# Area attention: rows stacked tile by tile, a longer lead of the maxima, and half of the values loaded during the last area

## The edit

The stacked queries are copied first, each group of copies waiting only for its own tile's evacuation; the keys follow. LEAD goes from 6 to 7, so the maxima begin one slot earlier; the last QK tile of group 0 moves from slot 17 to 16, the first two value pairs and the first denominator move too. In the last group of the last area GpSimd leaves out the three adds of the last sum, and TensorE multiplies the four parts with ones directly. `va` is allocated for the whole kernel, and the attention's buffers lie inside it; the first half of the values is loaded in the last area, as soon as its values are stored. The last stage's gather buffers also lie in `va`.

```diff
+        va = sb(top, "va", [P, KC, B, PAIRS, P])
+        va0, va1 = (va[:, half, :, :, :].rearrange("p b q c -> p (b q c)") for half in range(2))
+        xin = va0[:, 0:2048].rearrange("p (k n) -> p k n", k=KC)
...
+        pr = va1.rearrange("p (m h n) -> p m h n", m=NT, h=HQ)
...
-            V_SLOT = (1, 3, 7, 8)
-            QK_SLOT = ((10, 12, 14, 17), (6, 8, 11, 14))
+            V_SLOT = (0, 2, 7, 8)
+            QK_SLOT = ((10, 12, 14, 16), (6, 8, 11, 14))
-            LEAD = 6
+            LEAD = 7
-            DEN_SLOT = (19, 5)
+            DEN_SLOT = (24, 5)
...
-                for dst, r, src, t in ((qs2, 0, qkh, 0), (ks2, 0, qkh, 1), (qs2, 2, qkh, 0), (ks2, 1, qkh, 1),
-                                       (qs2, 1, qkl, 0), (ks2, 2, qkl, 1)):
+                for dst, r, src, t in ((qs2, 0, qkh, 0), (qs2, 2, qkh, 0), (qs2, 1, qkl, 0),
+                                       (ks2, 0, qkh, 1), (ks2, 1, qkh, 1), (ks2, 2, qkl, 1)):
                     if src is qkl:
                         eng.wait_ge(s_hl, qcount(j, g, (t + 1) * CH))
+                    else:
+                        eng.wait_ge(s_qke, qcount(j, g, (t + 1) * CH))
...
-                        sp.wait_ge(s_qke, qcount(j, g, QKN))
                         stack_rows(sp, j, odd, g, heads)
...
-                        sp.wait_ge(s_ms, j * (2 * HG) + (2 * g + 2))
                         for r, src in ((96, mhi), (97, mlo)):
+                            sp.wait_ge(s_ms, j * (2 * HG) + (2 * g + (r - 95)))
...
+                        if last:
+                            sp.wait_ge(s_stk[1], NA * STK)
+                            sp.wait_ge(s_vout, 16 * HG * NA)
+                            for a in range(NA):
+                                load_v(sp, 0, a)
...
-                            for k in range(NS):
+                            for k in range(NS - 1 if g and last else NS):
...
-                        pe.wait_ge(s_add, i * (HG * ADDS) + (g * ADDS + (c + 1) * CS * (SUM - 1)))
+                        sums = [psum[:, SUM_AT[c * CS + k], :, :] for k in range(CS)]
+                        if last and g and c:
+                            sums[1:] = [pr[:, NT - SUM + m, :, :] for m in range(SUM)]
+                            pe.wait_ge(s_add, i * (HG * ADDS) + (g * ADDS + (NS - 1) * (SUM - 1)))
+                            pe.wait_ge(s_e, i * (HG * EXN) + (E0 + g * EXN + EXN))
+                        else:
+                            pe.wait_ge(s_add, i * (HG * ADDS) + (g * ADDS + (c + 1) * CS * (SUM - 1)))
...
                     block_of(0, 0)
-                    for a in range(NA):
-                        load_v(0, a)
                     block_of(0, 1)
...
-            gat = sb(st, "gat", [P, RING, 4, C])
+            gat = va0[:, 0:RING * 4 * C].rearrange("p (r q c) -> p r q c", r=RING, q=4)
```

More of the change, by code:

```diff
@@ L120, in groupnorm_table, with load_v @@
             ch.wait()
[L123 to L127, removed]
+        va = sb(top, "va", [P, KC, B, PAIRS, P])
+        va0, va1 = (va[:, half, :, :, :].rearrange("p b q c -> p (b q c)") for half in range(2))
+        xin = va0[:, 0:2048].rearrange("p (k n) -> p k n", k=KC)
+        xn = va0[:, 2048:4096].rearrange("p (k n) -> p k n", k=KC)
+        qkh = va0[:, 4096:5120].bitcast(F16).rearrange("p (t n) -> p t n", t=2)
+        qkl = va0[:, 5120:6144].bitcast(F16).rearrange("p (t n) -> p t n", t=2)
+        qs0 = va0[0:98, 6144:10240].bitcast(F16).rearrange("p (g h n) -> p g h n", g=HG, h=HQ)
+        ks0 = va0[0:98, 10240:14336].bitcast(F16).rearrange("p (g h n) -> p g h n", g=HG, h=HQ)
+        wqk = va0[:, 14336:15360].rearrange("p (k o c) -> p k o c", k=KC, o=4)
+        wvs = va0[:, 15360:15872].rearrange("p (k c) -> p k c", k=KC)
+        vsh = va0[:, 15872:16128]
+        pr = va1.rearrange("p (m h n) -> p m h n", m=NT, h=HQ)
+        s_va = [sem("s_va0"), sem("s_va1")]
+        def load_v(sp, half, a):
+            src = v_d[half, a:a + 1] if isinstance(a, int) else v_d[half, bass.ds(a, 1)]
+            rows = slice(a * NT, a * NT + NT) if isinstance(a, int) else bass.ds(a * NT, NT)
+            sp.dma_start(va[:, half, :, :, :].rearrange("p b q c -> p (b q) c")[:, rows, :],
+                         src.rearrange("a p t c -> p (a t) c")).then_inc(s_va[half], 16)
         with ExitStack() as st:
@@ L261, in build @@
             ones = sb(st, "ones", [P, HD])
-            xin = sb(st, "xin", [P, KC, AN])
             cur = sb(st, "cur", [P, 4])
[L264 to L269, removed]
+            qs2 = [qs0, sb(st, "qs1", [98, HG, HQ, AN], F16)]
+            ks2 = [ks0, sb(st, "ks1", [98, HG, HQ, AN], F16)]
             vt = sb(st, "vt", [P, HG, NT, P])
@@ L274, in build @@
             mlo = sb(st, "mlo", [HQ * NT, HG, P], F16)
-            pr = sb(st, "pr", [P, NT, HQ, 512])
             psum = sb(st, "psum", [P, 3, HQ, 512])
@@ L356, in stack_rows @@
             def stack_rows(eng, j, odd, g, heads):
-                for dst, r, src, t in ((qs2, 0, qkh, 0), (ks2, 0, qkh, 1), (qs2, 2, qkh, 0), (ks2, 1, qkh, 1),
-                                       (qs2, 1, qkl, 0), (ks2, 2, qkl, 1)):
+                for dst, r, src, t in ((qs2, 0, qkh, 0), (qs2, 2, qkh, 0), (qs2, 1, qkl, 0),
+                                       (ks2, 0, qkh, 1), (ks2, 1, qkh, 1), (ks2, 2, qkl, 1)):
                     if src is qkl:
                         eng.wait_ge(s_hl, qcount(j, g, (t + 1) * CH))
+                    else:
+                        eng.wait_ge(s_qke, qcount(j, g, (t + 1) * CH))
                     for h in heads:
-                        eng.dma_start(dst[HD * r:HD * r + HD, odd, g, h, :], src[HD * h:HD * h + HD, t, :]
+                        eng.dma_start(dst[odd][HD * r:HD * r + HD, g, h, :], src[HD * h:HD * h + HD, t, :]
                                       ).then_inc(s_stk[g], 16)
@@ L382, in stack @@
                     def stack(j, odd, g, heads=range(HQ)):
-                        sp.wait_ge(s_qke, qcount(j, g, QKN))
                         stack_rows(sp, j, odd, g, heads)
                     def max_rows(j, odd, g):
-                        sp.wait_ge(s_ms, j * (2 * HG) + (2 * g + 2))
                         for r, src in ((96, mhi), (97, mlo)):
-                            sp.dma_start(qs2[r:r + 1, odd, g, :, :].rearrange("o h n -> o (h n)"),
+                            sp.wait_ge(s_ms, j * (2 * HG) + (2 * g + (r - 95)))
+                            sp.dma_start(qs2[odd][r:r + 1, g, :, :].rearrange("o h n -> o (h n)"),
                                          src[:, g, :]).then_inc(s_mrow[g], 16)
@@ L452, in body @@
                         for g in range(HG):
-                            for k in range(NS):
+                            for k in range(NS - 1 if g and last else NS):
                                 for x in range(1, SUM):
                                     add(i, g, k, x)
-                    gp.memset(ks2[96:98, :, :, :, :], MS).then_inc(s_ksz, 1)
+                    for odd in range(2):
+                        gp.memset(ks2[odd][96:98, :, :, :], MS).then_inc(s_ksz, 1)
+                        gp.wait_ge(s_ksz, odd + 1)
                     over_areas(gp, body)
@@ L687, in max_unit @@
                             pe.wait_ge(s_mf, mcount(j, g, USER[n] + 1))
-                        pe.matmul(mring[BANK[n]][:, :], qs2[0:96, odd, g, h, t * P:(t + 1) * P],
-                                  ks2[0:96, odd, g, h, c * 512:(c + 1) * 512], start=True, stop=True).then_inc(s_mm, 1)
+                        pe.matmul(mring[BANK[n]][:, :], qs2[odd][0:96, g, h, t * P:(t + 1) * P],
+                                  ks2[odd][0:96, g, h, c * 512:(c + 1) * 512], start=True, stop=True).then_inc(s_mm, 1)
                     def max_transpose(j, g, last):
@@ L705, in scores @@
                         pe.wait_ge(s_e, i * (HG * EXN) + (E0 + g * EXN + USER[n] + 1))
-                        pe.matmul(ering[BANK[n]][:, :], ks2[:, odd, g, h, m * P:(m + 1) * P],
-                                  qs2[:, odd, g, h, c * 512:(c + 1) * 512], start=True, stop=True).then_inc(s_s, 1)
+                        pe.matmul(ering[BANK[n]][:, :], ks2[odd][:, g, h, m * P:(m + 1) * P],
+                                  qs2[odd][:, g, h, c * 512:(c + 1) * 512], start=True, stop=True).then_inc(s_s, 1)
                     def weigh(i, g, step):
@@ L736, in denominators @@
                             pe.wait_ge(s_dn, i * (HG * CH) + (HG * CH - 1))
-                        for k in range(CS):
+                        for k, total in enumerate(sums):
                             for h in range(HQ):
-                                mm = pe.matmul(wbank[HD * h:HD * h + HD, :], ones[:, :], psum[:, SUM_AT[c * CS + k], h, :],
-                                               start=k == 0, stop=k == CS - 1, tile_position=(0, HD * h))
+                                mm = pe.matmul(wbank[HD * h:HD * h + HD, :], ones[:, :], total[:, h, :],
```

(22 more changed lines are left out.)

## What the kernel has to compute

```
qkv = bn(conv1x1(gn(x)))             # 16 areas of 1024 pixels, 8 heads of 32
attn = softmax(q k^T * 32**-0.5)     # per area and head, 1024 x 1024
out  = attn v
pe   = bn(depthwise7x7(v as image))
x    = x + bn(conv1x1(out + pe))
```

## Baseline

| | |
|---|---|
| profiled execution, time | 4752.82 us |
| its span | 4750.6 us |
| PE busy | 3974.6 us (84%) |
| DVE busy | 3347.5 us (70%) |
| POOL busy | 3233.6 us (68%) |
| one add of GpSimd (L449, onto a sum) | 4543 ns |
| one score matmul for the maxima (L688) | 395 ns |
| copies into stacked rows, issue of one (L363) | 590 ns |
| copies into stacked rows, issue to landing | 2.0 us |
| filter block of the next stage (toep), issue to landing | 8.0 us |

### Profiler output for the unedited kernel

One profiled execution on the slowest core, in us unless ns is written; L12 is line 12 of the kernel. 1 busy time (PEld: TensorE's weight loads), 2 busy tenths in 40 slices (PEclk: granted clock), 3 DMA queues, 4 the chain that ended last, 5 costly groups with the idle time before them and its releaser, 6 DMA issues. The chain is left out here.

```text
span 4750.6 us, 74708 instructions
## 1 busy us (share of the span) xinstructions
PE 3974.6 (84%) x18884; PEld 1792.6 (38%) x18884; DVE 3347.5 (70%) x6688; ACT 2277.3 (48%) x4341; POOL 3233.6 (68%) x1613
## 2 busy tenths in 40 slices
PE   2899998999999999999499979677788887778777
PEld 0233332333333333332299544343344443444433
DVE  6777777777777777776132723787888888888887
ACT  0455555555555555555232642344444444444444
POOL 1478888788788887788533210677777777777776
PEclk8899999999999999999799989899999999999999
DMA  4111111111111111111487876899999999999998
GB/s 180 47 52 46 49 43 54 41 44 53 52 49 47 44 54 43 42 52 32 198 312 271 333 234 149 335 370 366 351 367 367 364 369 367 362 368 371 366 355 319
DMA packets 301354, 940.29 MB, mean 198 GB/s; under 512 B 40752, under 2 KB 74160, under 8 KB 290656
## 3 DMA queue, kind: packets, MB, share of 16 engines
q0 software_dynamic: 165888, 604.05, 33.2%
q1 hardware_dynamic: 133984, 330.95, 20.7%
q10 hardware_dynamic: 1152, 1.57, 0.1%
HBM read 781.14 MB, written 104.43 MB: 186 GB/s over the span
## 5 line engine op out<-in xcount | busy, mean ns | idle before, releaser
L1395 POOL DMA_INDIRECT gat<-gather_table,idc x1152 | 1329.4, 1154 | 607.0 <-issue 461.9
L549 DVE TENSOR_REDUCE nmx<-mring 128x1 f32<-128x512 f32 x2048 | 1289.9, 679 | 444.3 <-PE mring L688 441.3
L519 ACT ACTIVATE pr<-ering 128x512 f32<-128x512 f32 x2048 | 1101.3, 602 | 864.0 <-PE ering L706 858.6
L449 POOL TENSOR_TENSOR psum<-psum,pr 128x2048 f32<-128x2048 f32 x256 | 1163.0, 4543 | 57.6 <-POOL psum L449 31.5
L1511 PE MATMUL pac<-smt,wds 128*128 128x512 f32 x2304 | 1092.2, 619 | 23.9 <-ACT smt L1410 23.7
L688 PE MATMUL mring<-ks,qs 96*128 96x512 f16 x2048 | 807.0, 395 | 121.1 <-DMA ks<-qkl 81.0
L449 POOL TENSOR_TENSOR psum<-pr 128x2048 f32<-128x2048 f32 x128 | 587.0, 4586 | 420.8 <-ACT pr L519 420.7
L706 PE MATMUL ering<-qs,ks 98*128 98x512 f16 x2048 | 795.5, 391 | 31.2 <-DMA qs<-mlo 20.5
L1410 ACT COPY smt<-ptr 128x512 f32<-128x512 f32 x576 | 335.5, 582 | 871.8 <-PE ptr L1523 871.3
L1463 DVE SCALAR_TENSOR_TENSOR pbb<-gat,wtc,pa 128x256 f32<-128x256 f32 x1152 | 511.8, 479 | 307.0 <-ACT pa L1420 180.6
L1523 PE MATMUL ptr<-cst,sm 128*128 128x128 f32 x2304 | 383.5, 293 | 365.5 <-DVE sm L1477 364.1
(11 more groups left out here) (132 smaller groups left out, 2550.0 us busy)
## 6 DMA issues: line engine op xcount, KB each, us to landing
toep<-toe SPq DMA_DIRECT2D x32, 2048.0 KB, 8.0
gather_table<-pix SPq DMA_DIRECT2D x64, 512.0 KB, 8.2
va<-v_pixel_major SPq DMA_DIRECT2D x40, 512.0 KB, 13.9
gat<-gather_table,idc POOLq DMA_INDIRECT x1152, 6.3
xs<-xa SPq DMA_DIRECT2D x16, 1024.0 KB, 5.1
xin<-xa SPq DMA_DIRECT2D x16, 1024.0 KB, 5.5
v_pixel_major<-vt SPq DMA_DIRECT2D x32, 512.0 KB, 3.0
attn_out<-yo SPq DMA_DIRECT2D x64, 256.0 KB, 2.5
```

The lines of the kernel that those rows point to most:

```text
L449: gp.tensor_tensor(total, part[0] if x == 1 else total, part[x], ALU.add).then_inc(s_add, 1)
L519: act.activation(pr[:, step % NT, n % HQ, :], ering[BANK[n]][:, :], ACT.Exp).then_inc(s_e, 1)
L549: dve.tensor_reduce(nmx[:, g, n // CH, n % CH:n % CH + 1], mring[BANK[n]][:, :], AX.X, ALU.max, negate=True).then_inc(s_mf, 1)
L1395: gp.indirect_dma_start(gat[:, r, :, :].rearrange("p q c -> p (q c)"), None, tab, bass.IndirectOffsetOnAxis(ap=idc[:, e, u:u + 1], axis=0) ...
```

## Measured

Run time went down by 1.6%.

The changed kernel takes 4690.38 us, the median of 4 runs (4683.87 to 4694.57), against 4764.18 us for the kernel before, the median of 4 runs (4761.62 to 4776.98); the ratio is 0.9839 with a 95% interval of 0.9817 to 0.986, so it is 67 to 87 us faster, by 1.6%. The profiled execution took 4691.3 us, with a span of 4689.2 us.

The account below looks back on a forecast made before the run. It took TensorE's in-order stream to bound the attention areas and GpSimd to pace their end; 80 to 90 us in the areas, about 11 at the end and about 20 at the handover made about 115 us: 4647 us, range 4615 to 4690.

Parts of the forecast that it names:

- the areas: Attention areas: stall on the next area's first row maxima costs some 6.5 us each, about 100 in 15; net 80 to 90.
- two dangers: In the areas: the last tile probably adds another low-half wait like the 13.0 us; VectorE's maxima may show more.
- the slow stretch behind the stall: After each area's 4.6 us idle: TensorE works 4.48 us at granted clock 0.56; at full clock about 2.5 us.
- Two fears: Another low-half wait like the 13.0 us; 8 MB of early loads delaying last maxima rows, part of the about 4775 us case.
- The end: End of attention, paced by GpSimd: three adds of 4.5 us go, first-denominator stall shrinks, twelve more products come: about 11 us.
- the handover: Attention to next stage: with half the values loaded before, TensorE starts with the first filter block, some 8 us in: about 20 us.

## Review

### Why the prediction was right in its mechanism and too large in its size

The prediction gave 4647 us, in a range of 4615 to 4690 us; the kernel took 4690.38 us, at the range's upper end. It forecast 115 us and 74 came, between the two medians (4764.18 and 4690.38 us). It gave 0.95 to "faster", which here means by 2% or more, and 0.03 to "same"; at 1.6% the change counts as the same. The range did not fit these chances: from 4667 us up it lay within 2% of the time before.

**The main cause of the gain is the order of the stacked copies.** The prediction said that TensorE's 4.6 us wait in each area for the last stacked keys would go because twelve copies instead of twenty-four stand behind the last key tile. It went: 70.8 us of these waits before, none between 150 and 2230 us after. With only the old order put back in the changed kernel they came back as 100 us and the kernel took 4819.59 us, 129 us more than with the new one and 60 us more than the kernel before (4759.47 us in those runs). The longer lead, the moved tiles, the early load and the shorter end were all still in that kernel, so without the new order they do not make it faster. Whether the new order needs the longer lead was not tried.

**The term that was mis-sized is the areas: 80 to 90 us forecast, 58 measured** (60.5 us up to the last reduction of the maxima, less 2.4 us gained at the start). The prediction counted about 100 us and took 10 to 20 us off for two dangers together, VectorE's maxima and one more wait for the low halves. TensorE's waits for the maxima alone rose from 35.7 to 66.9 us, which ate 31 us. Between the first and the last of these reductions TensorE's busy time fell by 18 us and its idle time by 40, which makes the 58 us; each line has the window, its length and, behind the comma, TensorE's busy time, first before, then after:

```profile
148.50:2235.50 2087.00, 1930.61 (x9894) 654.61 (x9894) 1542.34 (x2503) 1186.35 (x2228) 1677.81 (x369) 0.97 0.16 47
146.10:2175.00 2028.90, 1912.54 (x9877) 646.45 (x9881) 1582.51 (x2501) 1184.29 (x2226) 1681.95 (x368) 0.98 0.17 52
```

What lengthened the waits is VectorE's product of sums and reciprocals, which reads both operands from SBUF, as GpSimd's add does (the tile named `psum` lies in SBUF too). Its 64 instructions took 96.2 us before and 139.8 us after, summed over the trace. The timeline of the changed kernel shows one (start us, duration us):

```profile
1286.00 4.53 POOL L465 TENSOR_TENSOR psum<-psum,va 128x2048 f32<-128x2048 f32 x1 [0.18 <-POOL psum L465]
...
1287.40 3.68 DVE L614 TENSOR_TENSOR yo<-num,dnm 128x512 f32<-128x512 f32 x1
...
1290.71 4.73 POOL L465 TENSOR_TENSOR psum<-psum,va 128x2048 f32<-128x2048 f32 x1 [0.18 <-POOL psum L465]
1291.00 1.27 DVE L567 TENSOR_REDUCE nmx<-mring 128x1 f32<-128x512 f32 x2
1291.73 0.39 PE L706 MATMUL mring<-ks,qs 96*128 96x512 f16 x1 [2.06 <-DVE nmx L567]
1292.20 0.73 DVE L592 SCALAR_TENSOR_TENSOR va<-wbank,bsh,va 128x512 f16<-128x512 f32 x1
```

GpSimd's add runs from 1286.00 to 1290.53. VectorE's product, started at 1287.40, ends at 1291.08, 0.55 us after the add; alone it takes 0.67 us. The others behave alike: 62 of the 64 products of the changed kernel start while an add is running, and each ends about 0.55 us after that add. Only then come the maxima, and TensorE has waited 2.06 us for them. In the kernel before, the stall itself hid part of this: behind it GpSimd had nothing to add, and the product there took 0.67 us in area after area. One such place in the kernel before:

```profile
2112.26 0.67 DVE L596 TENSOR_TENSOR yo<-num,dnm 128x512 f32<-128x512 f32 x1
...
2113.43 4.53 POOL L449 TENSOR_TENSOR psum<-pr 128x2048 f32<-128x2048 f32 x1 [4.75 <-ACT pr L519]
```

With the stall gone an add is running there, and the same product takes 1.65 us, the next one 3.7 where it had taken 2.1 to 3.3.

The Trainium skill, "SBUF — State Buffer", section "SBUF: two separate sides", says that a VectorE operation with two SBUF inputs and a GpSimd operation that reads SBUF exclude each other, and that the later one waits for the whole of the earlier. The trace above agrees: 3.68 us for a product that needs 0.67. With the product replaced by a block transpose, which reads one SBUF operand and took 0.69 to 0.71 us every time, the waits for the maxima fell to 3.9 us and attention ended 116 us earlier (in one execution, with the division left out). So the limit that took over from the keys is this exclusion and not VectorE's load.

**The clock came back only in part.** The prediction counted some 2 us an area, 30 us in all, for the slow stretch behind the stall, all of it regained; TensorE's busy time fell by 18. Behind the new wait the clock falls too. Three stretches of the changed kernel (us; busy PE, PEld, DVE, ACT, POOL; granted clock; DMA share; GB/s) show the product starting, the wait, and what follows:

```profile
1286.00:1289.70 3.70, 3.67 (x18) 0.95 (x16) 3.70 (x4) 2.09 (x4) 3.70 (x1) 1.00 0.00 0
1289.70:1292.90 3.20, 0.39 (x1) 0.10 (x1) 3.20 (x5) 0.66 (x2) 3.02 (x2) 1.00 0.21 82
1292.90:1298.40 5.50, 5.42 (x16) 1.59 (x16) 2.76 (x6) 1.66 (x3) 2.54 (x1) 0.69 0.00 0
```

TensorE is busy for 0.39 of 3.20 us, and then works 5.5 us at a mean granted clock of 0.69, partly at the lower level of 1.2 GHz. From 275 to 2000 us the granted clock is 0.97 before, 0.98 after, and 1.00 with the transpose in the product's place.

**Two fears did not come true.** The last query and key tile, now two slots behind the one before, was to cost another wait for the low halves; that wait is 12.3 us where it was 13.0. The 8 MB of early loads were issued from 2155.65 us and had drained by about 2180 us, when the copies of the last maxima rows were issued (2180.97 us).

**The end and the handover were sized well.** The stretch from the last reduction of the maxima to the start of the last product is 8.4 us shorter (79.9 us before, 71.5 after; 11 forecast). TensorE now waits 1.92 us for the last sums instead of 9.59. The next stage begins its products 7.7 us after it asks for its first filter block, where it was 31.1 us before: 23.4 us against 20 forecast.

**One step was missing: the last stage.** The sum ended at the handover, as if nothing behind it changed. But the buffers of the gathers moved into the values' buffer. The kernel before with this move was 16 us slower (ratio 1.0033, 1.002 to 1.0046). Put together: 93.3 us gained up to the first gather, less 16, is 77 us; the measured ratio of 0.9839 says 77 us (67 to 87). The two misses, in the areas and here, went the same way and add up; only the width of the range kept the time at its edge. What stays open is why the place of a buffer costs the gathers time. The runs show only that the stage of 604 MB of gathers takes longer, 1775.3 us against 1742.0 from first to last; which of the moved buffers does it was not tried.

### What to carry to other kernels

When a stall is removed, ask which engines were resting in it. Here GpSimd's pause had let VectorE's product of two SBUF operands through in 0.67 us; without the pause it waited for adds of 4.5 us, on the path to TensorE. Before moving copies, look at what stands behind the last tile they need: here putting those that can go early in front of it made the gain, and the rest of the change, a longer lead included, was a loss without it. And put a term for every stage whose buffers move, even if its code does not.

### What the runs showed of the hardware

- A VectorE product of two SBUF operands that started beside one of GpSimd's adds of 4.5 us ended about 0.55 us after that add, 62 times out of 62, and took up to 4.21 us instead of 0.67; an operation of one SBUF operand in its place took 0.69 to 0.71 us in all 64 cases. The profile counts the time for which the product is held as busy: VectorE's busy time rose by 47 us at the same 6688 instructions.
- This exclusion cost more than the 63 us that TensorE's waits for the maxima fell by: with the product replaced attention ended 116 us earlier, with the granted clock at 1.00 instead of 0.98 from 275 to 2000 us.
- The same gathers into another place in SBUF went with a kernel slower by 0.33% (0.2% to 0.46%); the prediction had no term for it, and why is not known.
